# Linear attention over 16 images: k on 128 partitions in two halves, and two transposes a tile in place of four

### What does this kernel compute?

```python
def ref(x, Wq, bq, Wk, bk, Wv, bv, gamma):   # on the group-normalised x
    xf = x.reshape(b, c, n)                  # (16, 512, 4096), D = 64
    q = jnp.einsum('bcn,dc->bdn', xf, Wq) + bq[None, :, None]
    k = jnp.einsum('bcn,dc->bdn', xf, Wk) + bk[None, :, None]
    v = jnp.einsum('bcn,oc->bon', xf, Wv) + bv[None, :, None]
    vk = jnp.einsum('bcn,bdn->bcd', v, k)
    out = jnp.einsum('bcd,bdn->bcn', vk, q)
    return gamma * out.reshape(b, c, h, w) + x

x = x + ref(_gn(x), Wq, bq, Wk, bk, Wv, bv, gamma)   # _gn: 32 groups, eps 1e-5
```

### What does the change do?

k is written to an array of 128 partitions: the even chunks of 128 pixels of a tile to partitions 0 to 63, the odd ones to partitions 64 to 127, by two ScalarE instructions of 64x256 in place of one of 64x512. Each 128x128 transpose then turns two chunks at once, and its result has the layout that the four had. The product that adds up k for the value bias (L710) takes all 128 rows; its constant matrix is set to zero in rows 0 to 63, by one more GpSimd instruction at the start.

```diff
--- before.py
+++ after.py
@@ -131,8 +131,8 @@
         xT_lo = sb("xT_lo", [P, CHUNKS, C], f32r)
         xT_whole = sb("xT_whole", [P, C])
         kT_hl = [sb(f"kT_hl{i}", [P, CHUNKS, P], f32r) for i in range(2)]
-        k_row = sb("k_row", [P, TN])
-        k_nat = k_row[D:P, :]
+        PAIRS = CHUNKS // 2
+        k_rows = sb("k_rows", [P, PAIRS, P])
         W_raw = sb("W_raw", [P, CC, P])
         W_fold = [sb(f"W_fold{i}", [P, CC, P]) for i in range(2)]
         WvT = sb("WvT", [P, CC, C])
@@ -343,6 +343,8 @@
             nc.gpsimd.memset(minus_half[:, :], -0.5).then_inc(s_const0, 1)
             nc.gpsimd.memset(all_n[:, :], float(N)).then_inc(s_const0, 1)
             pool.wait_ge(s_const0, 4)
+            nc.gpsimd.affine_select(out=all_n[:, :], in_=all_n[:, :], compare_op=ALU.is_ge, fill=0.0, base=-D,
+                                    pattern=[[0, P]], channel_multiplier=1).then_inc(s_const, 1)
             nc.gpsimd.affine_select(out=identity[:, :], in_=identity[:, :], compare_op=ALU.not_equal, fill=1.0,
                                     base=0, pattern=[[-1, P]], channel_multiplier=1).then_inc(s_const, 1)
 
@@ -465,8 +467,11 @@
                 act.wait_ge(s_proj, n + 1)
 
                 wait_count(act, s_kT, n)
-                nc.scalar.activation(k_nat, ps_qk[t % 2][D:P, :], ACT.Identity, bias=b_fold[parity][D:P, :])\
-                    .then_inc(s_k, 1)
+                k = ps_qk[t % 2][D:P, :].rearrange("d (i h n) -> d h i n", h=2, n=P)
+                for h in range(2):
+                    last = nc.scalar.activation(k_rows[h * D:(h + 1) * D, :, :], k[:, h, :, :], ACT.Identity,
+                                                bias=b_fold[parity][D:P, :])
+                last.then_inc(s_k, 1)
 
             def q_high(p, parity, t):
 
@@ -542,7 +547,7 @@
         @block.tensor
         def _(pe):
 
-            pe.wait_ge(s_const, 2)
+            pe.wait_ge(s_const, 3)
             pe.wait_ge(s_weights, 2 * 16)
             for c in range(CC):
                 last = nc.tensor.transpose(ps_xT[0][:, c * P:(c + 1) * P], W_nat[:, c * P:(c + 1) * P],
@@ -601,9 +606,8 @@
 
                     pe.wait_ge(s_taken, p * TAKEN + 3)
                 settle(pe)
-                for j in range(CHUNKS):
-                    last = nc.tensor.transpose(ps_kT[:, j * D:(j + 1) * D], k_nat[:, j * P:(j + 1) * P],
-                                               identity[D:P, D:P])
+                for i in range(PAIRS):
+                    last = nc.tensor.transpose(ps_kT[:, i * P:(i + 1) * P], k_rows[:, i, :], identity[:, :])
                 last.then_inc(s_kT, 1)
 
             def x_kT(p, s):
@@ -707,7 +711,7 @@
 
                     wait_count(pe, s_kTlo, tile_no(p, KSUM_TILES))
                     pe.wait_ge(s_taken, p * TAKEN + 2)
-                    last = nc.tensor.matmul(bank[:, 0:P], all_n[D:P, :], ksum_rows[D:P, :], start=True, stop=True)
+                    last = nc.tensor.matmul(bank[:, 0:P], all_n[:, :], ksum_rows[:, :], start=True, stop=True)
                 last.then_inc(s_sprod, 1)
 
             def period(p, parity):
@@ -763,7 +767,7 @@
         @block.vector
         def _(dve):
 
-            dve.wait_ge(s_const, 2)
+            dve.wait_ge(s_const, 3)
             for h in range(2):
                 nc.vector.tensor_tensor(fold_halves[:, h * D:(h + 1) * D], identity[:, 0:D], identity[:, D:P],
                                         ALU.add).then_inc(s_free, 1)
```

### What did one profiled run look like?

The page is one execution under the profiler, slowest core; times in us unless marked ns, Lnnn a source line. Parts: engine busy times, 40 slices in busy tenths (PEclk is TensorE's granted clock), DMA queues, the critical chain, the costliest instruction groups (busy, mean ns, idle before and its releaser), DMA issues.

```text
span 1412.2 us, 23575 instructions
## 1 busy us (share of the span) xinstructions
PE 1347.0 (95%) x6148; PEld 889.5 (63%) x6148; DVE 1037.8 (73%) x1831; ACT 661.7 (47%) x1217; POOL 772.0 (55%) x978
## 2 busy tenths in 40 slices
PE   0999999999999999999999999999999999999997
PEld 0666666566665666656666666666666666666663
DVE  6485968679595795958779496884968769596656
ACT  0564544545454454544545345454454445445450
POOL 2474655646456464646646466564656636566460
PEclk9999999999999999999999999999999999999998
DMA  7423909358191663909457192762909449092326
GB/s 282 163 76 121 357 16 343 122 176 301 66 354 59 242 235 117 358 12 319 151 191 286 41 352 86 258 220 96 358 27 315 161 149 328 35 353 90 150 90 238
DMA packets 140543, 271.76 MB, mean 192 GB/s; under 512 B 8560, under 2 KB 8560, under 8 KB 140400
## 3 DMA queue, kind: packets, MB, share of 16 engines
q1 hardware_dynamic: 140400, 270.04, 53.6%
HBM read 135.79 MB, written 134.22 MB: 191 GB/s over the span
## 4 chain that ended last, share of the span: by engine, by line
PE 82%; DVE 10%; issue 4%; ACT 1%; SPq 1%; DMA 1%; DVEq 0%; POOL 0%; ACTq 0%; POOLq 0%
PE ps_qk L577 28%; PE ps_xT L589 13%; PE ps_S L620 8%; PE ps_ring L678 8%; PE ps_ring L674 8%; PE ps_S L621 7%; DVE bn L778 4%; PE ps_ring L647 4%; PE ps_kT L605 3%; DVE xT_lo L837 2%; ACT xT_hi L494 1%; DVE mv L791 1%; PE ps_ring L632 1%; PE ps_ring L703 1%; SPq L300 1%
## 5 line engine op out<-in xcount | busy, mean ns | idle before, releaser
L403 POOL TENSOR_TENSOR xT_lo<-xT_whole,xT_hi 128x512 fp32r<-128x512 f32 x240 | 307.9, 1283 | 516.0 <-ACT xT_whole L501 513.5
L494 ACT ACTIVATE xT_hi<-ps_xT 128x512 fp32r<-128x512 f32 x512 | 305.9, 597 | 513.6 <-PE ps_S L621 465.3
L577 PE MATMUL ps_qk<-X,W_fold 128*128 128x512 f32 x1024 | 529.7, 604 | 1.2 <-POOL W_fold L367 1.2
L589 PEld LDWEIGHTS ps_xT<-identity,X 128*128 128x128 f32 x2048 | 255.8, 142 | 247.8 <-issue 237.0
L385 POOL TENSOR_SCALAR X<-X,scale_a,beta 128x512 f32<-128x512 f32 x512 | 390.9, 775 | 9.3 <-POOL scale_a L372 9.0
L880 DVE TENSOR_TENSOR X<-ps_ring,X 128x512 f32<-128x512 f32 x496 | 328.6, 684 | 67.7 <-PE ps_ring L678 64.0
L778 DVE BATCH_NORM_STATS2 bn<-X 128x6 f32<-128x512 f32 x512 | 323.6, 680 | 4.1 <-DMA X<-in_x_dram 3.4
L589 PE MATMUL ps_xT<-identity,X 128*128 128x128 f32 x2048 | 311.0, 275 | 0.0
L837 DVE TENSOR_TENSOR xT_lo<-ps_xT,xT_hi 128x512 fp32r<-128x512 f32 x272 | 185.6, 682 | 158.8 <-ACT xT_hi L494 157.6
L620 PE MATMUL ps_S<-xT_hi,kT_hl 128*128 128x512 f32 x512 | 235.3, 460 | 18.3 <-issue 16.5
L577 PEld LDWEIGHTS ps_qk<-X,W_fold 128*128 128x128 f32 x1024 | 189.6, 192 | 56.0 <-issue 17.7
(11 more groups left out here) (81 smaller groups left out, 898.3 us busy)
## 6 DMA issues: line engine op xcount, KB each, us to landing
X<-in_x_dram SPq DMA_DIRECT2D x256, 512.0 KB, 5.8
out_dram<-X SPq DMA_DIRECT2D x256, 512.0 KB, 4.5
X<-in_L_conv_Wv_dram SPq DMA_DIRECT2D x1, 1024.0 KB, 12.8
xT_whole<-in_L_conv_bv_dram SPq DMA_DIRECT2D x1, 256.0 KB, 6.3
X<-in_L_conv_Wq_dram SPq DMA_DIRECT2D x1, 128.0 KB, 2.5
X<-in_L_conv_Wk_dram SPq DMA_DIRECT2D x1, 128.0 KB, 2.7
b_raw<-in_L_conv_bq_dram SPq DMA_DIRECT2D x1, 0.2 KB, 6.0
b_raw<-in_L_conv_bk_dram SPq DMA_DIRECT2D x1, 0.2 KB, 5.9
```

Of the source, the lines that this page charges most:

```text
L403: nc.gpsimd.tensor_tensor(xT_lo[:, j, :], xT_whole[:, :], xT_hi[:, j, :].bitcast(f32), ALU.subtract).then_inc(s_xTlo[BY_POOL], 1)
L494: nc.scalar.activation(xT_hi[:, s % CHUNKS, :], ps_xT[s % 2][:, :], ACT.Copy).then_inc(s_xThi, 1)
L577: mm = nc.tensor.matmul(ps_qk[t % 2][:, :], W_fold[parity][:, c, :], X[parity][:, c, t * TN:(t + 1) * TN], start=(c == 0), stop=(c == CC - 1))
L589: last = nc.tensor.transpose(ps_xT[s % 2][:, c * P:(c + 1) * P], X[parity][:, c, s * P:(s + 1) * P], identity[:, :])
```

### What were the times without the change?

| | |
|---|---|
| median of 3 runs | 1415.08 us |
| span of the profiled execution | 1412.2 us |
| TensorE matmul busy | 1347.0 us (95%), 6148 instructions |
| TensorE weight load busy | 889.5 us (63%) |
| VectorE busy | 1037.8 us (73%) |
| ScalarE busy | 661.7 us (47%) |
| GpSimd busy | 772.0 us (55%) |
| DMA engines, share of the span | 53.6% |
| chain of waits, share on TensorE | 82% |
| chain of waits, share of the k transposes (L605) | 3% |

### What did the forecast say?

TensorE was taken to bound the kernel: 0.21 us saved at each tile's k transposes, 27 us over 128 tiles, plus a small part of up to 12 us from the way in, gave 1386 us, range 1373 to 1399.

### Faster or slower?

Run time went down by 3.1%.

The kernel after took 1369.93 us (median of 4 runs, 1366.09 to 1370.73), that of before 1413.90 us beside it (median of 4): a ratio of 0.9688, with a 95% interval of 0.967 to 0.9707. Timed a second time, on another occasion, it took 1370.75 us beside 1414.61 us, again 0.9688. So the change takes off 44 us. The forecast had the direction and missed the size: 1386 us was said, with a range down to 1373.

What follows compares the result with a forecast made beforehand.

Steps and rivals of the forecast that it cites:

- TensorE bounds the kernel and its time comes off the end: At the k transposes, waits run through TensorE alone; time off its queue should come off the span, for each of 128 tiles.
- the price goes by the number of instructions: At the k transposes: two full ones should take 0.18 us in place of 0.39, saving 0.21 us, or 27 us over 128 tiles.
- the matmul behind the group: Behind the four k transposes: read as 0.43 us where it otherwise takes 0.23; no saving stated for it.
- The way in: Step into the k transposes: the 0.09 us lost may be the 64-row tile change; up to 12 us more, small part counted.
- the k-sum product is worth at most 2 us: The product that adds up k, 16 times in the run: stays as it is, within 2 us.
- ScalarE's longer copy doesn't reach the end: ScalarE's write of k in two instructions: some 0.1 us more each tile, with 0.74 us idle before the next copy; end unaffected.

### Why the direction was right and the size too small

**The main cause.** The kernel gained 44 us (1413.9 to 1369.9) because TensorE no longer leaves its 128-row shape. A visit, that is going from 128-row matmuls to 64-row ones and back, cost about 0.34 us at the k transposes, with two of them in it or with four. There were 128 such visits, one a tile, and 16 more at the product that adds up k for the value bias (the k-sum product), where the way past it was 0.39 us longer than in the full shape. With the same four 64-row transposes of a tile merely split into two visits, the kernel took 1451.5 us beside 1412.8: 38.75 us for 112 more visits and no more work. With k in the lower 64 rows in place of the upper ones, and the same four transposes, nothing changed (1413.9 beside 1414.6), so it is the shape that costs and not its place.

**Right: TensorE bounds the kernel and its time comes off the end.** By the steps between matmul starts, the groups of k transposes, one group a tile, lost 46.4 us over the 128 tiles and the 16 k-sum products 6.3 us (16 times 0.393), together 52.7. TensorE's waits for VectorE grew by 9.0 us: at the statistics of the images from 29.6 to 35.6 us, at the transposes of x from nothing to 3.0 us. 52.7 less 9.0 is 43.7 us, and the timed runs show 44. The two profiled executions differ by more, 47.8 us. In the one of before TensorE worked for 20.3 us at the 1.2 GHz level of its granted clock, in the one after for 6.8 us (the mean granted clock was 0.991 and 0.995). At half the clock the 13.5 us more cost up to 6.8 us, by estimate, which is enough for the 4.1 us that are left.

**Wrong: that the price goes by the number of instructions.** The prediction took the 0.39 us of four 64-row transposes as four equal prices, saw 0.09 us each for the full transposes of x, and concluded that halving the count saves 0.21 us a tile. Neither average was a price. The 0.39 us held a fixed cost: inside the group the 64-row transposes follow each other after 63 ns, but the second starts 112 ns after the first, and the matmul behind the last one 153 ns after it, where behind a full transpose it is 27. The full ones are 109 ns apart, those of x too; their 0.09 was an average with the short last step.

A group of 64-row transposes costs 0.34 us and then 0.063 for each transpose. The way from the start of the output product ahead to the start of the second product of x and k behind takes 464 ns where no group stands in it. What a group of 64-row transposes adds to that is 588 ns for four, and 462 ns for two in the kernel that left two of the four out. A group of full transposes costs 0.11 us for each and nothing else; by the same measure that is 216 ns for two, and 440 ns for four in the kernel that issued each full transpose twice. So two wide transposes for four narrow ones is nearly an even trade, 0.22 us for 0.25, and the fixed 0.34 us is the gain. Two runs show that the count is not what pays. With two of the four 64-row transposes left out the kernel took 1400.4 us beside 1412.8, 12 us less, where the prediction had 27 us for the same fall in count. With four full transposes, the old count, it took 1395.2 us, and 17.6 of the 44 us stayed. That the direction came out right is therefore in the main due to the shape, to which the forecast gave only a small part.

**Wrong: the matmul behind the group was left out of the saving.** The prediction read off the chain of waits that a group costs about 0.58 us: 0.39 for the transposes, and 0.20 because the matmul behind them takes 0.43 us for 0.23. Then it took a saving on the first term alone and gave no reason for leaving the second. In the chain of the kernel after, the transposes take 0.22 us and the matmul behind them 0.23. So the first term saved 0.17 us (0.21 was forecast), and the second 0.20, which is 26 us over 128 tiles, where nothing was forecast.

**Too small: the way in.** The forecast saw the step into the group at 0.32 us where 0.23 is usual, named the change of shape as a possible cause, and counted a small part of it. All of it went: the step was 231 ns after, on the median, in place of 327. The chain's 0.39 us runs from the end of one matmul to the end of another and holds this step already, so it is no third term beside the two above.

**Wrong: that the k-sum product is worth at most 2 us.** It has two instructions each time in both forms. It too was a visit to the 64-row shape: from the matmul ahead of it to the second one behind it 1275 ns before and 882 after, 6.3 us in all. With that product alone put back to 64 rows the kernel took 1378.7 us, where the whole change took 1370.8 and 1369.9 on two occasions.

**Right: ScalarE's longer copy doesn't reach the end.** The estimate of 0.1 us a tile was too low: two instructions of 256 columns took 470 ns each, 0.94 us for 0.685, so 0.26 us more. There were 0.74 us of idle time behind the copy, and 0.48 are left; TensorE waits for the copy nowhere in the trace.

**Not foreseen: VectorE's waits.** VectorE has as much to do in a shorter time (76% busy in place of 73). TensorE's waits for it at the statistics grow as the kernel gets faster: 29.2 us at 1451 us, 29.6 at 1414, 31.0 at 1400, 32.0 at 1395, 34.9 at 1379, 35.6 at 1370. No run isolated them; that VectorE's work for each image fills more of a shorter period is argued from this row of numbers, not shown.

### What carries over to other kernels?

In a stream of full matmuls that bounds a kernel, count the visits to another tile shape, and not the small instructions: here each visit cost 0.34 us, the time of three full 128x128 transposes, before it had done any work. Packing two halves onto 128 partitions paid here, and so did padding a small product to the full shape with zeros, although that computes twice as much. Where the small shape must stay, put its instructions together in one visit. Don't divide a group's time by its count before its edges have been looked at: the starts of the neighbouring matmuls and weight loads tell a fixed cost from a price for each. And when a cost has been read in two terms, say of each what the change does to it.

### What did the runs show of the hardware that was not expected?

- A change from the 128x128 to the 64x128 shape and back costs about 0.34 us with float32 transposes; with a float32 product of two instructions the way past it was 0.39 us longer. No weight load is started ahead across it: at the 288 edges of the 64-row groups the load came 1 to 3 ns before its matmul, and 24 to 230 ns before it at the same places in one shape.
- The cost is the same for the upper and the lower 64 rows (1413.88 us beside 1414.61, ratio 1.0004, 0.9991 to 1.0018).
- A float32 transpose of 64 rows into 64 columns follows another after 63 ns, a full 128x128 one after 109 ns.
- Two ScalarE copies of 64x256 from PSUM took 0.94 us, one of 64x512 took 0.685.
